# One tile earlier for the last group's routing, split scatters, and a register load in another place

### Which function is being tuned?

```python
x = _layer_norm(src + attn, ln1_g, ln1_b)
keys = (x @ router_w + router_b)[..., 0]
expert_idx = jnp.remainder(jnp.floor(keys).astype(jnp.int32), N_EXPERTS)
for e in range(N_EXPERTS):
    h = jax.nn.relu(x @ W1[e] + b1[e])
    y = h @ W2[e] + b2[e]
    ff_out = ff_out + jnp.where((expert_idx == e)[..., None], y, 0.0)
return _layer_norm(x + ff_out, ln2_g, ln2_b)
```

### What was edited?

It has three parts.

1. `router(3)` moves to the end of TensorE's iteration 2, behind `output(1)`, and `ranks(3)` to the end of iteration 3. On VectorE `route` moves from iteration 3 to the end of iteration 2, and `places` and `steering` from iteration 4 to the end of iteration 3. Group 3 alone is concerned.
2. `scatter_rows` of group 3 is called twice, with two scatters each: the first two ahead of root 1, the others behind it.
3. `value_load` leaves `biased`. A new function `choose(i)` does it. It is called for tile i + 2 behind the addition of tile i + 1. Only for the first tile of a phase (0, 5 and 9) it stays in front of the tile's own addition, behind the wait for the phase's steering.

```diff
--- before.py
+++ after.py
@@ -539,12 +539,12 @@
                     wait(pool, "cum_r", t)
                     pool.tensor_tensor(before[:, t + 1, :], before[:, t, :], mask[:, t, :], ALU.add).then_inc(s["cum_r"], 1)
 
-            def scatter_rows(g):
+            def scatter_rows(g, first=0, last=TPC):
 
                 pool.wait_ge(s["place_r"], g + 1)
                 pool.wait_ge(s["xh1_r"], g + 1)
                 pool.wait_ge(s["x1b_r"], g + 1)
-                for t in range(TPC * g, TPC * g + TPC):
+                for t in range(TPC * g + first, TPC * g + last):
                     pool.indirect_dma_start(table.ap(), bass.IndirectOffsetOnAxis(place[:, t:t + 1], 0),
                                             pay[:, t, :], None).then_inc(scattered[g], 16)
 
@@ -589,11 +589,13 @@
                                         rows[:, 0:P], None, bounds_check=NT * P - 1, oob_is_err=False).then_inc(s["out_done"], 16)
 
             for p in range(PAIRS_OF_TILES):
+                if p == 1:
+                    scatter_rows(NG - 1, 0, 2)
                 spread(p)
                 if p == 0:
                     running_counts(NG - 1)
                 if p == 1:
-                    scatter_rows(NG - 1)
+                    scatter_rows(NG - 1, 2, 4)
                 if p >= 1:
                     put(2 * p - 1)
                 put(2 * p)
@@ -978,15 +980,15 @@
                     hidden(i + 1)
                 if i == 2:
                     back_to_cols(NG - 1)
-                if i == 3:
-                    router(NG - 1)
                 if 0 <= i < NS:
                     turn_hidden(i)
                 if 0 <= i - 1 < NS:
                     output(i - 1)
                 if i == -1:
                     project(NG - 1)
-                if i == 4:
+                if i == 2:
+                    router(NG - 1)
+                if i == 3:
                     ranks(NG - 1)
 
 
@@ -1518,9 +1520,12 @@
 
             chosen = {}
 
+            def choose(i):
+                chosen[i] = dve.value_load(steer[0:1, 1, i:i + 1], min_val=0, max_val=(NE - 1) * P)
+
             def biased(i):
 
-                at = chosen[i] = dve.value_load(steer[0:1, 1, i:i + 1], min_val=0, max_val=(NE - 1) * P)
+                at = chosen[i]
                 dve.wait_ge(s["hid_p"], i + 1)
                 wait(dve, "hidT_p", i - 1)
                 dve.tensor_tensor(hid[:, i % 2, :], bank[i % 2][:, :], b1_bc[:, bass.ds(at * FC, DFF)], ALU.add).then_inc(s["hid_r"], 1)
@@ -1547,8 +1552,11 @@
             for i in range(-1, NS + 3):
                 if i + 1 in first_slot[:-1]:
                     dve.wait_ge(s["steer_r"], phase_of(i + 1) + 1)
+                    choose(i + 1)
                 if i + 1 < NS:
                     biased(i + 1)
+                if i + 2 < NS and i + 2 not in first_slot:
+                    choose(i + 2)
                 if 0 <= i - 1 < NS:
                     gathered(ch, i - 1)
                 if 0 <= i - 3:
@@ -1557,9 +1565,9 @@
                     first = first_norm(NG - 1, norms)
                 if i == 1:
                     finish_first(NG - 1, first)
+                if i == 2:
+                    route(ch, NG - 1)
                 if i == 3:
-                    route(ch, NG - 1)
-                if i == 4:
                     places(ch, NG - 1)
                     steering(ch, len(PHASES) - 1)
```

### Where does the old version spend its time?

One profiled execution on the slowest core, in us unless ns is written; L12 is line 12 of the kernel. 1 busy time (PEld: TensorE's weight loads), 2 busy tenths in 40 slices (PEclk: granted clock), 3 DMA queues, 4 the chain that ended last, 5 costly groups with the idle time before them and its releaser, 6 DMA issues.

```text
span 369.7 us, 7952 instructions
## 1 busy us (share of the span) xinstructions
PE 275.6 (75%) x2807; PEld 198.5 (54%) x2807; DVE 247.4 (67%) x664; ACT 191.2 (52%) x357; POOL 144.8 (39%) x333
## 2 busy tenths in 40 slices
PE   2675766697687638679889888997875887589970
PEld 1243454365455426465667567667665655467650
DVE  5987799879878771455367649856843566527772
ACT  4334988979976856524644654564322142124310
POOL 1126566655754540150005104702400423716655
PEclk9998899989988965957999999999966899869995
DMA  5899910000000300000000000100210120241000
GB/s 151 233 331 336 320 60 1 0 2 0 0 4 0 113 0 2 0 2 0 2 4 4 2 2 2 62 2 16 88 31 2 45 73 9 80 129 45 19 23 19
DMA packets 19806, 20.46 MB, mean 55 GB/s; under 512 B 1554, under 2 KB 18224, under 8 KB 19640
## 3 DMA queue, kind: packets, MB, share of 16 engines
q1 hardware_dynamic: 18392, 16.77, 15.5%
q0 software_dynamic: 1376, 3.18, 2.5%
HBM read 7.85 MB, written 12.29 MB: 54 GB/s over the span
## 4 chain that ended last, share of the span: by engine, by line
PE 36%; DVE 30%; POOL 13%; issue 10%; ACT 6%; DMA 2%; DVEq 1%; POOLq 1%; SPq 0%; ACTq 0%
PE bank L822 8%; POOL ln_tmp L453 5%; DVE pair_st L1260 5%; DVE early L1254 4%; DVE mneg L1390 4%; PE bank L607 3%; PE scores L792 3%; PE scores L795 2%; PE scores L946 2%; DVE sums L1398 2%; PE bank L966 1%; DVE early L1272 1%; PE scores L633 1%; PE scores L799 1%; PE bank L738 1%
## 5 line engine op out<-in xcount | busy, mean ns | idle before, releaser
L1126 ACT ACTIVATE probs<-scores 128x1024 f32<-128x1024 f32 x32 | 32.8, 1024 | 54.8 <-PE scores L799 54.8
L1390 DVE TENSOR_REDUCE mneg<-scores 128x8 bf16<-128x1024 f32 x32 | 39.0, 1219 | 24.7 <-PE scores L792 22.2
L1254 DVE TENSOR_TENSOR_SCAN early<-a_both,bank 128x512 f32<-128x512 f32 x32 | 38.9, 1215 | 4.9 <-issue 4.7
L428 POOL TENSOR_SCALAR a_both<-early 128x508 f32<-128x508 f32 x32 | 19.5, 610 | 34.8 <-ACT early L1023 30.9
L1398 DVE RECIPROCAL sums<-bank 128x128 f32<-128x128 f32 x16 | 15.3, 957 | 23.6 <-PE bank L822 23.5
L646 PE MATMUL scores<-ident,early 128*128 128x128 f32 x64 | 16.8, 329 | 17.4 <-DVE early L1272 16.5
L607 PE MATMUL bank<-ident,early 128*128 128x128 f32 x136 | 24.8, 313 | 4.9 <-ACT h_fwd L1040 2.1
L799 PE MATMUL scores<-mnegT,pick 32*128 32x128 bf16 x256 | 27.8, 240 | 0.0
L453 POOL TENSOR_TENSOR ln_tmp<-ln_tmp,minus_half 128x8 f32<-128x8 f32 x16 | 26.4, 1648 | 1.2
L1023 ACT ACTIVATE early<-scores,gate_wT 128x512 f32<-128x512 f32 x28 | 20.0, 713 | 11.1 <-issue 4.4
L646 PEld LDWEIGHTS scores<-ident,early 128*128 128x128 f32 x64 | 10.4, 170 | 27.9 <-issue 27.9
(11 more groups left out here) (262 smaller groups left out, 796.1 us busy)
## 6 DMA issues: line engine op xcount, KB each, us to landing
sorted_rows<-blank SPq DMA_DIRECT2D x1, 8710.0 KB, 32.5
late<-sorted_rows SPq DMA_DIRECT2D x15, 130.0 KB, 2.1
x_rows<-in_x_dram SPq DMA_DIRECT2D x4, 256.0 KB, 3.1
w_s<-in_L_ffn_W_dram SPq DMA_DIRECT2D x1, 1024.0 KB, 6.4
w_s<-in_L_ffn_W_dram SPq DMA_DIRECT2D x4, 256.0 KB, 7.1
a_both<-in_L_ffn_b_dram SPq DMA_DIRECT2D x1, 1024.0 KB, 4.7
x_rows<-sorted_rows SPq DMA_DIRECT2D x4, 130.0 KB, 2.1
ctx_rows<-in_ctx_dram SPq DMA_DIRECT2D x1, 256.0 KB, 3.3
```

What stands on the lines that cost most here:

```text
L1126: act.activation(probs[:, n % 2, 1 - h::2, :].rearrange("p (j i) q -> p j i q", i=2), exp_banks.rearrange("p i j q -> p j i q"), ACT.Exp, ...
L1254: dve.tensor_tensor_scan(out_s, a, b, 0.0, ALU.mult, ALU.add).then_inc(s["s_ready"], 1)
L1390: dve.tensor_reduce(mneg[:, n % 2, h::2, 0:4], max_banks, AX.X, ALU.max, negate=True).then_inc(s["mx_r"], 1)
```

### What were the times without the change?

| what | value |
|---|---|
| median of 3 runs | 372.34 us (372.08 to 372.59) |
| the profiled execution | 371.93 us |
| its span, first to last instruction | 369.7 us |
| mean granted TensorE clock | 0.892 |
| busy PE, DVE, ACT, POOL over the span | 75%, 67%, 52%, 39% |

### What was expected?

Expert stage bound by a latency chain to tile 9, then TensorE at half clock, then VectorE's 2.58 us tile and GpSimd's puts. 372.34 less 1.9 (scatters), 1.6 (load) and 0.3 (clock) gives 368.5 us; range 367.1 to 370.2.

### Did it help?

New time over old: 0.989, so faster.

The changed kernel takes 369.27 us at the median of 4 runs (366.83 to 369.39), the kernel before 372.46 (four runs, 372.08 to 378.29). The ratio is 0.989, with a 95% interval of 0.986 to 0.992: faster by some 1% on the forecast's side, 0.8 us above the forecast median of 368.5 and inside its range. The profiled execution took 369.33 us, its span is 367.5.

What follows compares the result with a forecast made beforehand.

Steps and rivals of the forecast that it cites:

- Route, counts, ranks, places, steering: Group 3's steps on VectorE, GpSimd and TensorE: mask at 306.8, places ending 309.7 and steering issued 311.7, both four microseconds sooner.
- The scatters: GpSimd's queue: group 3's last scatter starts at 316.6 against 318.49, 1.9 us won.
- The upper bound: Largest gain at group 3's last scatter, if the register load hides altogether: 2.1 us.
- the added wait: On GpSimd, root of pair 1 waits for `gathered(3)` until about 314, costing 0.6 us of GpSimd's time.
- small edits: Loads of tiles 1 to 4 and 6 to 8, moved behind additions, cost nothing beyond 0.2 us, hidden by waits.
- The load: In the tail, the load behind the addition cuts VectorE's tile from 2.58 to 2.32 us, TensorE bounds: 1.6 us won.
- Rival 1: In the tail the load waits for the addition's end, VectorE's tile takes 2.66 us; 370.7 us in all; chance 10%.
- The clock: TensorE's low clock around tile 9's landing rises 6.0 us after the restart, 0.3 us won.
- The sum: Whole kernel: 1.9 + 1.6 + 0.3 = 3.8 us won, giving 368.5 us.
- The forecast's own measure of noise: Whole kernel: a measurement tells about 0.2%, 0.7 us, from no change.
- clock low longer: On TensorE, the clock stays low 3.4 us longer after the restart: 2.1 us won, 370.2 us; chance 8%.
- root wait longer: On GpSimd, root waits 1.9 us longer for `gathered(3)`, restart not sooner, only the tail wins: 370.4 us; chance 6%.
- the slower one: The root's wait for `gathered(3)` is large; slower if it ends from 317.9 on, 373.5 us at 319; chance 4%.

Runs made afterwards that it cites:

- e3: Changed kernel with all four scatters of group 3 behind root 1, no split; 374.13 us (median of 6), 0.998 of before.
- e10: Kernel before with parts 1 and 2 alone, plus 40 unneeded transposes on TensorE ahead of tile 9; 369.93 us, one run.
- e1: Kernel before with part 3 alone, the register load behind the addition; 371.15 us (median of 6), 0.9948 of before.
- e9: Kernel before with 40 unneeded transposes on TensorE ahead of tile 9; 376.34 us, one run.
- e8: Changed kernel with 40 unneeded transposes on TensorE ahead of tile 9; 366.21 us (median of 4), 0.974 of before.
- e7: Changed kernel with the register load behind the addition done twice per tile; 375.81 us (median of 10), 1.002 of before.
- e5: Changed kernel with all four scatters of group 3 ahead of root 1; 369.24 us (median of 4), 0.990 of before.
- e4: The changed kernel itself, run again; 370.04 us (median of 6), 0.992 of before.
- e2: Kernel before with parts 1 and 2 alone, the load still in front of the addition; 373.23 us (median of 6), 0.996 of before.
- e6: Changed kernel with all four scatters of group 3 ahead of put 0 and root 1; 366.57 us (median of 4), 0.981 of before.

### Why was the prediction right, and where it was off?

- *Route, counts, ranks, places, steering.* Each landmark came within 0.15 us. The rule by which they were placed, whatever is latest among the engine's own queue and its releasers, held, including that places wait for `finished(0)` and not for the ranks.
- *The scatters.* 1.9 forecast, 1.83 measured; the restart's 2.10 has 0.27 in addition from a scatter that landed faster and 0.1 from SP, and loses 0.1 by a slower transfer of the tile, all as executions differ. The closeness is in part luck. `gathered(3)` ended 0.15 us sooner than reckoned, and root 1 then took 1.33 us to the next scatter, not 1.20. The upper bound was added up wrongly too: a load that hid altogether would have given 2.2, not 2.1. e3 shows that the added wait is at root 1 and that the split is what makes the step pay. One gain was put in the wrong place: I put all of the load's worth into the tail and took "small edits" as nothing. The runs with transposes show 0.22 us of the last scatter to be the load's (23.52 - 23.30), because the addition of tile 4 no longer carries one between mask and places. The moves alone are worth 1.60 there (25.12 in before, 23.52 in e10, both with the clock at 1.00 at the reciprocal).
- *The load.* 1.6 forecast. In the tail 1.68 was measured with the low stretch where before has it (41.42 - 39.74, e1), and 1.79 with the clock at 1.00 (38.88 in e9, 37.09 in e8). The mechanism held: in the tail TensorE became the bound at 2.41. VectorE's tile is 2.14 us and not 2.32, because with one load `gathered` stands 0.75 behind the addition and not 0.91; as TensorE bounds, this changed no more than the slack, and e7 shows how large that is. Rival 1, by which a load waits for the engine, is ruled out. This is also what became of the reading of the Trainium skill (VectorE: DVE Perf Modes, "The DRAIN you can't avoid") that would have applied it to register loads: the trace disagrees, with 0.75 us from an addition of 0.69 to the instruction behind the load.
- *The clock.* The mis-sized term: 0.3 forecast, 0.46 measured, as what the fall costs is 2.54 us in before (41.42 - 38.88) and 2.08 in the changed kernel (39.17 - 37.09). The length of the low stretch was right, 6.8 us in both; the time from idling to the fall was not. It was 3.2 us here and 4.3 before, and between 2.0 (e7) and 4.9 (e3) in the eight profiles that have a fall. In all eight the stretch is 6.8 to 6.9 us long. So the rise behind the restart is the time to the fall, plus 6.8, less the wait: 6.7 us in e5 (3.21 + 6.84 - 3.36), 4.2 in e3 (4.88 + 6.86 - 7.56), and 3.6 in e7 (2.02 + 6.86 - 5.28). With such a spread in the time to the fall, a term of 0.46 on the forecast's side is one draw and not a property of the change; that both profiles of the changed kernel rose within 0.3 us of each other does not settle it. That the moment of the fall varies agrees with what the Trainium skill says (TensorE: Matmul & The Clock Gate, "Part 1: The HAM clock gate"), that the monitor runs free of the kernel's work; no run here shows the monitor itself.
- *The sum.* 2.10 + 1.79 + 0.46 = 4.35 for the last put, 3.8 forecast. From there to the end of the span it takes 4.44 us in after and 4.11 in before, so 4.0 are left. The profiled execution of after is 2.6 us shorter than that of before: 4.0, less the 1.8 us by which the stage began late, and 0.4 outside of the span (1.8 us against 2.2). That the median, which moved by 3.2, came within 0.8 us of the forecast is therefore in part luck: a gain somewhat larger than forecast met a late start that the change has nothing to do with. The forecast's own measure of noise, 0.7 us, was far too small, for the six runs of the changed kernel in e4 reach over 3.7 us. One of the first four runs, at 366.83, lies 2.4 us and more below the others, and without its trace it stays open why.
- *The rivals.* The same-side ones (clock low longer, root wait longer) and the slower one did not come. The root did wait, 0.45 us, where 0.6 was reckoned.

### What carries over to other kernels?

Where several producers feed one in-order queue, ask at each place which waiting instruction stands ahead of the urgent ones: moving the places four microseconds sooner paid only for the two scatters that were put ahead of a root, and most of it was still lost to a put and a root that nobody needed yet. In this kernel a register load beside a 0.69 us vector instruction cost the one behind it 0.14 us (0.75 against 0.61), which the tail could bear; in front of the addition it left VectorE idle for over half a microsecond. When times scatter by more than the effect, compare landmarks inside the stage, counted from one that the change can't move, and look at the clock at that landmark too.

### What did the runs show of the hardware?

- The start of the same instruction, with nothing changed ahead of it, lay anywhere from 293.0 us (e7) to 303.8 us (e2). Whole times scatter accordingly: before took from 371.6 us up on the chip of e1 to e4, the changed kernel there from 368.8 to 372.5.
- A wait of TensorE for 2.2 us left the granted clock at 1.00 (e6); waits of 3.4 us (e5) and longer, left unfilled, were followed by a low stretch of 6.8 to 6.9 us, half or more of it behind the restart while TensorE was busy. The length of the wait does not decide alone: before had 1.99 us of idling ahead of the ranks and then a clock of 0.50 from 313.6 to 317.0 us, and e9, with the same order and the same 1.99 us, had none. That earlier stretch cost nothing ahead of the restart: e9 stands 0.23 us behind before at the mask, ahead of it, and 0.24 at the last scatter.
- Each microsecond of low clock behind the restart cost about 0.4 us at the end: 1.6 for 4.2 in e3, 2.08 for 5.2 in the changed kernel, 2.65 for 6.4 in e1, each against the tail of 37.09 in e8.
- An indirect DMA on GpSimd recurs every 1.26 us when queued behind another (313.14 to 314.40 in after), but starts 0.8 us after its releaser when it had to wait for one: `put(0)` in after starts 0.82 behind the end of `finished(0)` (310.55 + 0.35 to 311.72).
